# Taking the products of zeros out of the last part of linear attention

## The chip, the cores and the metric

The kernel runs on one Trainium2 chip, as one program on each of its 8 cores. The cores share no data: each computes its own stretch of tokens. Each core has TensorE (PE in the profile; PEld is its weight load), VectorE (DVE), ScalarE (ACT), GpSimd (POOL) and SyncE (SP). The metric is the device time in microseconds (us) of the slowest core.

## The reference

Two batches of 1024 tokens of width 128 go through linear attention and then through six layers of windowed attention and a gated feed-forward. All is f32.

```python
# linear attention: 16 heads of 8
K = X.reshape(B, L, H, d)
Q = rms_norm_multihead((X @ Wq.T).reshape(B, L, H, d), q_norm_w)
V = rms_norm_multihead((X @ Wv.T).reshape(B, L, H, d), v_norm_w)
W = jnp.cumsum(jnp.einsum('blhd,blhe->blhde', K, V), axis=1)
out = jnp.einsum('blhd,blhde->blhe', Q, W).reshape(B, L, D)
...
x = x + _layernorm(linear_attention(_layernorm(x)))
...
# six layers, each:
x = attn_layer(shift_tokens(x), Wqkv[i], q_scale[i], k_scale[i], Wo[i]) + x
x = ffn_layer(shift_tokens(x), ln_g[i], ln_b[i], W1[i], b1[i], W2[i], b2[i]) + x
...
# in attn_layer: 16 heads of 64, window 32
q, k, v = jnp.split(x @ Wqkv, 3, -1)
q, k = rotary(l2norm(q) * qs), rotary(l2norm(k) * ksc)
out = local_attention(q, k, v)
```

## The kernel before, in words

Tokens are tiled in blocks of 128, one token on each partition. Each batch is split over four cores; a core gets 384 tokens of output (three blocks) and one block before them (the halo), and for linear attention also the four blocks ahead of those.

The program is two blocks of engine code, one after the other, with a barrier of all five engines between them (`L220` is the branch at the end of the first). In each block every engine has a list of calls written out by hand, which sets its order; semaphores say what it waits for.

The first block, `linear_attention`, normalises and projects x, forms outer products of keys and values (`outer`), sums them over the tokens with a triangular matrix on TensorE (`sum_outer`, L343), keeps a running state for the earlier blocks (`add_state` L329, kept by VectorE at L561), reads it out (`read_state`, L352), and lastly adds the result to x, normalises it (`xm`, made on GpSimd at L678 and scaled by ScalarE at L464) and transposes it (`turn_mixed`, L368; ScalarE copies the transpose to `x0T`, L469).

The second block, `layers`, starts with ScalarE making `xs` out of `x0T` (L1206, L1207). Then TensorE projects it to k, q and v (L899): six products of 128x512 in a row for the first token block, each seen as two MATMUL records. ScalarE squares k and q (L1227) and copies v (`vtok`, L1238), VectorE turns them (`rot`, L1486, L1498), GpSimd adds and scales; TensorE transposes the result (L911), and so on.

At some places TensorE is given products of zeros (`idle`, which calls `keep_awake`, L162): a matrix of zeros in bf16 with itself, 384 or 512 columns, whose result nobody reads. They are written into a bank of PSUM that is free at that point. `filler16` is that matrix. The program begins with 26 of them. Four groups stand in the last part of `linear_attention`, written to the bank of `ps_sums(2)`; the wait on `sums_weighed` ahead of the first makes sure that VectorE has read that bank. Eleven more stand in `layers` ahead of the first transposes of k.

Of the kernel before, what the change touches and what calls it, by code (L numbers as in the profile page):

```python
# [22 lines left out]
P = 128  # L23
# [134 lines left out]
def keep_awake(pe, kept, dst, count):  # L158

    wide = dst.shape[1] // P  # L160
    for _ in range(count):
        pe.matmul(dst, kept.filler16[:, :], bcast(kept.filler16[:, :], 1, wide), start=True, stop=True,  # L162
                  skip_group_check=True)
# [47 lines left out]
def linear_attention(nc, x_in, wqv_in, lin_w_in, square_in, weights, kept, x1, x0T, xT, square, center_w, eps):  # L211
# [8 lines left out]
    with ExitStack() as ctx:  # L220
# [3 lines left out]
        def sem(name):  # L224
            return ctx.enter_context(nc.semaphore(name))
# [23 lines left out]
        def ps_qv(i):  # L249
            return large[:, i * 512:(i + 1) * 512].rearrange("p (n d) -> p n d", n=PB)[:, :, cols(i)]  # L250

        def ps_sums(f):
            return large[:, (f % 2) * 1024:(f % 2 + 1) * 1024]
# [4 lines left out]
        def cols(i):  # L258

            return slice(0 if i < WHOLE else P, 2 * P)  # L260

        def heads(i):
# [9 lines left out]
        outer_ready, sums_done, sums_weighed, reduced = (  # L272
            sem("outer_ready"), sem("sums_done"), sem("sums_weighed"), sem("reduced"))
# [10 lines left out]
        @block.sync  # L284
        def _(sp):
            for i in range(PARTS):
                at = (PREFIX + i * PB) % LB * P
                sp.dma_start(x[:, part(i), :], x_in[at:at + PB * P, :].rearrange("(n p) d -> p n d", p=P))\
                  .then_inc(x_loaded[i], 16)

            sp.wait_ge(x_loaded[PARTS - 1], 16)
            weights.load_tables(sp)
            for layer in range(2):
                weights.load_wqkv(sp, layer)
                weights.load_wo(sp, layer)
                weights.load_w1(sp, layer)
                weights.load_w2(sp, layer)

        @block.tensor
        def _(pe):  # L300
            def idle(count, dst=ps_filler):
                keep_awake(pe, kept, dst, count)

            def turn_keys(i):
                pe.wait_ge(norm_x.done, i + 1)
                if i >= 2:
                    pe.wait_ge(keysT_copied, i - 1)
                for k in range(PB):
                    last = pe.transpose(ps_turn[i % 2][:, k * P:(k + 1) * P], xn[:, i * PB + k, :], ident)
                last.then_inc(keysT_done, 1)  # L310

            def project(i):
                if i == 0:
                    pe.wait_ge(w_loaded, 32)
                pe.wait_ge(keysT_copied, i + 1)
                for k in range(PB):
                    last = pe.matmul(ps_qv(i)[:, k, :], xnT[:, i * PB + k, :], wqv[:, cols(i)], start=True, stop=True)
                last.then_inc(qv_done, 1)

            def turn_queries(i):  # L320
                pe.wait_ge(keysT_copied, PARTS)
                pe.wait_ge(qv_weighted, i + 1)
                for k in range(PB):
                    last = pe.transpose(ps_turn[i % 2][:, k * P:(k + 1) * P], qv[:, i * PB + k, 0:P], ident)
                last.then_inc(queriesT_done, 1)

            def add_state(s, first, signal):

                inst = pe.matmul(ps_state, xn[:, s, :], qv[:, s, P:2 * P], start=first, stop=True,  # L329
                                 skip_group_check=True)  # L330
                if signal:
                    inst.then_inc(state_done, 1)

            def sum_outer(f):

                pe.wait_ge(outer_ready, f + 1)
                if f < 2:
                    pe.wait_ge(qv_scaled, 2 * (f + 1))
                else:
                    pe.wait_ge(sums_weighed, 2 * (f - 1))  # L340
                flat = outer[:, f % 2, :, :, :].rearrange("p h e d -> p (h e d)")
                for c in range(2):
                    pe.matmul(ps_sums(f)[:, c * 512:(c + 1) * 512], causal, flat[:, c * 512:(c + 1) * 512],  # L343
                              start=True, stop=True).then_inc(sums_done, 1)

            def read_state(f):

                pe.wait_ge(state_kept, f + 1)
                pe.wait_ge(queriesT_copied, f // PB + 1)
                if f >= 1:  # L350
                    pe.wait_ge(out_added, f)
                pe.matmul(ps_out, qT[:, f, :], state[:, f % 2, :], start=True, stop=True).then_inc(out_done, 1)  # L352

            def add_prefix():
                pe.wait_ge(qv_weighted, PARTS)
                for s in range(FULL, LB):
                    add_state(s, s == FULL, s == LB - 1)

            def add_block(f):
                pe.wait_ge(state_kept, f)  # L360
                add_state(f - 1, False, True)

            def turn_mixed(f):
                pe.wait_ge(norm_m.done, f + 1)
                pe.wait_ge(queriesT_copied, WHOLE)
                if f >= 2:
                    pe.wait_ge(x0T_copied, f - 1)
                pe.transpose(ps_turn[f % 2][:, 0:P], xm[:, f, :], ident).then_inc(x0T_done, 1)  # L368

            pe.wait_ge(filler_set, 1)  # L370
            idle(26)
            pe.wait_ge(c_loaded, 16)
            turn_keys(0)
            idle(2)
            project(0)
            idle(1)
            turn_keys(1)
            turn_keys(2)
            idle(2)
            project(1)  # L380
            project(2)
            turn_keys(3)
            idle(2)
            project(3)
            turn_queries(0)
            idle(3)
            sum_outer(0)
            idle(8)
            sum_outer(1)
            add_prefix()  # L390
            turn_queries(1)
            add_block(1)
            read_state(0)
            sum_outer(2)
            add_block(2)
            read_state(1)
            sum_outer(3)
            add_block(3)
            read_state(2)
            pe.wait_ge(sums_weighed, 6)  # L400
            idle(10, ps_sums(2)[:, 0:3 * P])
            read_state(3)
            idle(6, ps_sums(2)[:, 0:3 * P])
            turn_mixed(0)
            idle(10, ps_sums(2)[:, 0:3 * P])
            turn_mixed(1)
            turn_mixed(2)
            idle(6, ps_sums(2)[:, 0:3 * P])

        @block.scalar  # L410
        def _(act):
# [1539 lines left out]
```

## Time and profile before

| | |
|---|---|
| runs shown | 477.37, 446.21 and 449.33 us, median 449.33 |
| profiled execution, its own time | 445.95 us |
| span of the slowest core in it (core 3) | 444.2 us |
| spans of cores 0, 1, 4, 5 | 426.3, 425.9, 426.6, 426.0 us |
| spans of cores 2, 3, 6, 7 | 443.2, 444.2, 444.1, 444.0 us |

The profile shows one execution. Spans run from a core's first instruction to its last. PEclk is the clock that TensorE was granted, as a part of its full speed of 2.4 GHz, a mean over the stretch. Busy times of TensorE are of pipelined products, whose modelled ends overlap.

### The profile page before, as it was taken

How to read it: one execution, taken by the hardware profiler on the slowest of the kernel's cores; microseconds unless marked ns; L12 is line 12 of the kernel's file. 1: busy time of each engine (PE TensorE's matmuls, PEld its weight loads, DVE VectorE, ACT ScalarE, POOL GpSimd, SP SyncE). 2: the span in 40 equal slices, each digit the busy share in tenths (PEclk: the TensorE clock that was granted, in tenths of full speed). 3: DMA queues.
4: the chain of work that ended last, by engine and by line, in shares of the span. 5: the costliest groups of instructions: out<-in, count | busy, mean ns of one | idle time of the engine just before them, and what ended most of it. 6: DMA issues, size and time to landing. Idle time of an engine off the chain costs nothing.

```text
span 444.2 us, 11654 instructions; the slowest of 8 cores (425.9 to 444.2 us)
## 1 busy us (share of the span) xinstructions
PE 418.6 (94%) x4220; PEld 294.1 (66%) x4220; DVE 317.9 (72%) x782; ACT 306.3 (69%) x690; POOL 288.1 (65%) x279
## 2 busy tenths in 40 slices
PE   8888999999999999999999999999999999998995
PEld 4453467677777767676767676676777667666773
DVE  3893868676767675758786877878696787877543
ACT  4358443567666676768787877778787777876565
POOL 7795889656565656565765668686666868665300
PEclk9999888888888888889999999999999999999999
DMA  5991550323624423634425373336625133150500
GB/s 95 263 307 33 95 91 6 60 38 55 185 41 103 105 40 60 180 61 105 87 37 109 132 143 82 64 65 173 115 80 96 31 69 67 29 97 4 96 1 18
DMA packets 94062, 39.08 MB, mean 88 GB/s; under 512 B 82104, under 2 KB 92086, under 8 KB 93238
## 3 DMA queue, kind: packets, MB, share of 16 engines
q1 hardware_dynamic: 93574, 37.82, 38.9%
q10 hardware_dynamic: 432, 0.52, 0.9%
q8 instruction: 34, 0.56, 0.5%
q14 instruction: 22, 0.18, 0.1%
HBM read 18.21 MB, written 0.20 MB: 41 GB/s over the span
## 4 chain that ended last, share of the span: by engine, by line
PE 78%; ACT 8%; issue 3%; DVE 2%; POOL 0%; ACTq 0%; DVEq 0%; POOLq 0%
PE tile L899 23%; PE tile L911 13%; PE tile L955 9%; PE tile L970 9%; PE pm_a L992 9%; PE pm_a L1021 5%; PE pm_b L1038 3%; ACT pT L1261 2%; PE tile L949 2%; PE pm_a L998 2%; PE pm_b L1021 2%; PE pm_b L1009 1%; ACT xs L1277 1%; ACT squares L1227 1%; DVE mid L1594 1%
## 5 line engine op out<-in xcount | busy, mean ns | idle before, releaser
L899 PE MATMUL tile<-wqkv,xs 128*128 128x512 f32 x228 | 123.1, 641 | 1.7 <-ACT xs L1207 0.9
L1802 POOL TENSOR_TENSOR squares<-squares 128x512 f32<-128x512 f32 x76 | 76.1, 1002 | 65.5 <-ACT squares L1227 62.5
L1809 POOL TENSOR_TENSOR rot<-rot,root 128x512 f32<-128x512 f32 x76 | 76.9, 1042 | 51.7 <-DVE root L1532 51.6
L1791 POOL TENSOR_TENSOR rot<-rot,rot_sin 128x512 f32<-128x512 f32 x76 | 94.6, 1273 | 2.7 <-DVE rot_sin L1498 2.7
L1486 DVE TENSOR_TENSOR rot<-tile,table 128x512 f32<-128x512 f32 x76 | 52.0, 686 | 34.0 <-ACT squares L1227 29.9
L1498 DVE TENSOR_TENSOR rot_sin<-tile,table 128x256 f32<-128x256 f32 x152 | 56.5, 414 | 0.1
L899 PEld LDWEIGHTS tile<-wqkv,xs 128*128 128x128 f32 x228 | 38.8, 203 | 17.9 <-issue 13.7
L911 PEld LDWEIGHTS tile<-square,probs 128*128 128x128 f32 x304 | 36.1, 146 | 21.2 <-issue 15.0
L911 PE MATMUL tile<-square,probs 128*128 128x128 f32 x304 | 46.3, 289 | 2.7 <-ACT probs L1248 1.0
L911 PEld LDWEIGHTS tile<-square,rot 128*128 128x128 f32 x304 | 38.3, 152 | 13.2 <-issue 9.7
L911 PE MATMUL tile<-square,rot 128*128 128x128 f32 x304 | 46.0, 289 | 1.0 <-ACT attnT L1268 0.7
L1227 ACT ACTIVATE squares<-tile 128x512 f32<-128x512 f32 x76 | 43.4, 593 | 4.5 <-PE tile L899 4.3
L992 PEld LDWEIGHTS pm_a<-attnT,wo 128*128 128x128 f32 x304 | 38.2, 203 | 11.0 <-issue 11.0
L970 PE MATMUL tile<-vwin,pT 128*32 128x128 f32 x1216 | 40.0, 286 | 4.7 <-ACT pT L1261 4.7
L955 PE MATMUL tile<-kT,qT 128*32 128x128 f32 x1216 | 43.6, 287 | 0.0
L970 PEld LDWEIGHTS tile<-vwin,pT 128*32 128x32 f32 x1216 | 34.6, 114 | 9.8 <-issue 8.8
L992 PE MATMUL pm_a<-attnT,wo 128*128 128x128 f32 x304 | 40.4, 290 | 0.1
L955 PEld LDWEIGHTS tile<-kT,qT 128*32 128x32 f32 x1216 | 32.8, 114 | 11.0 <-issue 11.0
L1268 ACT ACTIVATE attnT<-tile 128x512 f32<-128x512 f32 x38 | 22.4, 598 | 19.8 <-PE tile L911 18.3
L1333 ACT ACTIVATE gate<-pm_a,b 128x128 f32<-128x128 f32 (+1 forms) x36 | 13.2, 366 | 28.6 <-PE pm_a L1021 28.6
L1587 DVE TENSOR_TENSOR probs<-tile,rinv 128x512 f32<-128x512 f32 x38 | 26.2, 691 | 9.3 <-issue 5.3
L1557 DVE TENSOR_REDUCE rowmax<-tile 128x8 f32<-128x512 f32 x38 | 26.0, 685 | 7.9 <-PE tile L955 7.5
(150 smaller groups left out, 702.5 us busy)
## 6 DMA issues: line engine op xcount, KB each, us to landing
vwin<-vtok SPq DMA_DIRECT2D x114, 128.0 KB, 2.9
wqkv<-in_wqkv SPq DMA_DIRECT2D x6, 1536.0 KB, 9.0
vwin<-vtok SPq DMA_DIRECT2D x76, 64.0 KB, 2.2
wo<-in_wo SPq DMA_DIRECT2D x6, 512.0 KB, 4.5
w<-in_w SPq DMA_DIRECT2D x6, 341.0 KB, 3.2
scales<-in_scales SPq DMA_DIRECT2D x1, 768.0 KB
w<-in_w SPq DMA_DIRECT2D x12, 64.0 KB
x<-in_x SPq DMA_DIRECT2D x4, 128.0 KB, 5.5
```

Source lines behind the costliest of these rows:

```text
L899: pe.matmul(dst[:, c * 512:(c + 1) * 512], xs1[:, n % 2, :], wqkv[:, layer % 2, k * INNER + c * 512:k * INNER + (c + 1) * 512], start=True ...
L911: last = pe.transpose(dst[:, f * P:(f + 1) * P], src[:, f * P:(f + 1) * P], ident)
L955: last = pe.matmul(pair[rows, :, :], qT[:, u, f, rows], kT[:, f, :, before(n, w):before(n, w) + 2 * WIN], start=False, stop=True, skip_gro ...
L970: last = pe.matmul(dst[rows, 2 * f * DH:2 * (f + 1) * DH], pT[:, u, f, rows], vwin[:, u, w, f, :, :], start=True, stop=True)
L992: last = pe.matmul(p_wo, wo[:, layer % 2, f, :], attnT[:, f, :], start=(f == 0), stop=(f == FT - 1))
L1021: last = pe.matmul(p_up[t][0:rows, half * P:(half + 1) * P], w1[:, layer % 2, half * FF + at:half * FF + at + rows], xn2[:, :], start=True ...
L1227: act.activation(squares[:, k, c * 512:(c + 1) * 512], tile(use, n)[:, c * 512:(c + 1) * 512], ACT.Square).then_inc(S[f"{use}_squared"], 1)
L1486: dve.tensor_tensor(rot[:, n % 2, k, heads_of(half), :, :].rearrange("p h a d -> p h (a d)"), tile(use, n)[:, bank(half)].rearrange("p (h ...
L1498: dve.tensor_tensor(rot_sin[:, k, heads_of(half), a, :], v[:, :, 1 - a, :], bcast(sin, 1, HEADS // 2), ALU.mult).then_inc(S[f"{use}_turned ...
L1791: pool.tensor_tensor(r, r, rot_sin[:, k, heads_of(half), :, :].rearrange("p h a d -> p (h a d)"), ALU.add)\
L1802: pool.tensor_tensor(kept_part, kept_part, added_part, ALU.add).then_inc(S[f"{use}_folded"], 1)
L1809: pool.tensor_tensor(r, r, bcast(root[:, n % 2, heads], 2, DH), ALU.mult)\
```

## The change

Four groups of products of zeros, 32 in all, and the wait on `sums_weighed` ahead of them are taken out of TensorE's list. The 26 at the start of the program, the smaller groups after them, and those in `layers` stay. Nothing else is changed; what stands behind the change moves up by five lines, so that L899 of before is L894 of after.

```diff
@@ -397,15 +397,10 @@
             sum_outer(3)
             add_block(3)
             read_state(2)
-            pe.wait_ge(sums_weighed, 6)
-            idle(10, ps_sums(2)[:, 0:3 * P])
             read_state(3)
-            idle(6, ps_sums(2)[:, 0:3 * P])
             turn_mixed(0)
-            idle(10, ps_sums(2)[:, 0:3 * P])
             turn_mixed(1)
             turn_mixed(2)
-            idle(6, ps_sums(2)[:, 0:3 * P])
 
         @block.scalar
         def _(act):
```

On TensorE, from the last state read to the barrier, this is what stands in a row, before (-) and now (+). L352 reads the state, L368 transposes `xm`, L162 are the products of zeros, L220 is the branch into the second block.

```order
-L352 MATMUL ps_lin_small<-state,qT_lin 128x128
-L162 MATMUL ps_lin_large<-filler 128x384 x10
-L352 MATMUL ps_lin_small<-state,qT_lin 128x128
-L162 MATMUL ps_lin_large<-filler 128x384 x6
-L368 MATMUL ps_lin_small<-square,xm 128x128
-L162 MATMUL ps_lin_large<-filler 128x384 x10
-L368 MATMUL ps_lin_small<-square,xm 128x128 x2
-L162 MATMUL ps_lin_large<-filler 128x384 x6
+L352 MATMUL ps_lin_small<-state,qT_lin 128x128 x2
+L368 MATMUL ps_lin_small<-square,xm 128x128 x3
 L220 UNCONDITIONAL_BRANCH
```

The reads of the state and the transposes keep their order; only the groups between and behind them are gone.

## Rows read from the trace of the kernel before

**Rows 1.** Spans and mean granted clock of each core.
```profile
core 0: 426.3 us, clock 0.999
...
core 2: 443.2 us, clock 0.930
core 3: 444.2 us, clock 0.931
core 4: 426.6 us, clock 0.999
```

**Rows 2.** Core 3 by stretches: length, busy PE PEld DVE ACT POOL, PEclk, DMA.
```profile
43.00:44.00 1.00, 0.78 (x3) 0.14 (x1) 1.00 (x4) 0.98 (x3) 0.97 (x2) 0.89 0.00 0
44.00:45.00 1.00, 0.66 (x2) 0.36 (x3) 1.00 (x3) 0.46 (x2) 1.00 (x2) 0.81 0.00 0
...
204.00:205.00 1.00, 1.00 (x8) 0.73 (x6) 0.17 (x2) 0.98 (x2) 0.00 (x0) 0.90 0.56 169
205.00:206.00 1.00, 1.00 (x33) 0.81 (x32) 1.00 (x3) 0.99 (x3) 0.00 (x0) 1.00 0.00 0
```

**Rows 3.** Timeline of PE, core 3: start, us, what, count, idle before and its end.
```profile
29.27 1.79 PE L162 MATMUL ps_lin_large<-filler 128*128 128x384 bf16 x10
31.68 0.49 PE L352 MATMUL ps_lin_small<-state,qT_lin 128*128 128x128 f32 x2 [0.62 <-DVE state L561]
32.01 1.14 PE L162 MATMUL ps_lin_large<-filler 128*128 128x384 bf16 x6
33.34 0.33 PE L368 MATMUL ps_lin_small<-square,xm 128*128 128x128 f32 x1 [0.20 <-ACT xm L464]
33.51 1.79 PE L162 MATMUL ps_lin_large<-filler 128*128 128x384 bf16 x10
35.52 0.77 PE L368 MATMUL ps_lin_small<-square,xm 128*128 128x128 f32 x2 [0.22 <-ACT xm L464]
36.13 1.14 PE L162 MATMUL ps_lin_large<-filler 128*128 128x384 bf16 x6
38.21 5.44 PE L899 MATMUL tile<-wqkv,xs 128*128 128x512 f32 x12 [0.95 <-ACT xs L1207]
```

**Rows 4.** The projections L899 alone, core 0: stretch, busy PE, PEld, PEclk, DMA.
```profile
38.00:43.00 5.00, 5.00 (x12) 2.10 (x12) 1.00 0.00 0
43.00:48.00 5.00, 3.86 (x9) 1.36 (x8) 1.00 0.38 62
...
58.00:63.00 5.00, 2.62 (x6) 0.98 (x6) 1.00 0.57 99
98.00:103.00 5.00, 2.05 (x4) 0.60 (x4) 1.00 0.33 54
```

**Rows 5.** The page, core 3: busy times; the chain that ended last by engine.
```profile
PE 418.6 (94%) x4220; PEld 294.1 (66%) x4220; DVE 317.9 (72%) x782; ACT 306.3 (69%) x690; POOL 288.1 (65%) x279
...
PE 78%; ACT 8%; issue 3%; DVE 2%; POOL 0%; ACTq 0%; DVEq 0%; POOLq 0%
```

**Rows 6.** Timeline of ACT, core 3, around the barrier and the first projections.
```profile
36.33 0.28 ACT L469 ACTIVATE x0T<-ps_lin_small 128x128 f32<-128x128 f32 x1 [0.17 <-PE ps_lin_small L368]
37.53 0.31 ACT L1206 ACTIVATE xs<-x0T 64x128 f32<-64x128 f32 x1 [0.93 <-PEq L220]
...
40.53 2.04 ACT L1227 ACTIVATE squares<-tile 128x512 f32<-128x512 f32 x4
...
43.09 1.19 ACT L1238 ACTIVATE vtok<-tile 128x512 f32<-128x512 f32 x2
```

**Rows 7.** Core 3 by stretches, at the end of the program (columns of rows 2).
```profile
440.00:441.00 1.00, 0.29 (x2) 0.10 (x1) 0.49 (x2) 0.94 (x7) 0.00 (x0) 1.00 0.00 0
...
443.00:444.00 1.00, 0.00 (x0) 0.00 (x0) 0.00 (x0) 0.00 (x0) 0.00 (x0) 0.85 0.22 65
```

**Rows 8.** Timeline of PE at the start of the program, core 3, then core 2.
```profile
0.99 7.24 PE L162 MATMUL ps_lin_small<-filler 128*128 128x384 bf16 x26 [0.99 <-POOL filler L645]
...
1.00 6.37 PE L162 MATMUL ps_lin_small<-filler 128*128 128x384 bf16 x26 [1.00 <-POOL filler L645]
```

## The prediction

> **What bounds the kernel now.** I read four views, in this order. First the spans and clocks of the cores [rows 1], because the time is that of the slowest core. The reader is to see two groups: the slowest of cores 0, 1, 4 and 5 takes 426.6 us at a mean granted clock of 0.999, while cores 2, 3, 6 and 7 take 443.2 to 444.2 us at 0.93 (two cores of each group have their rows; the others are alike). All eight run the same program on equally large data, so 444.2 - 426.6 = 17.6 us of the time belong to a clock, not to work. Next the same core in narrow stretches [rows 2]: on core 3 the granted clock is full until some way into the stretch 43 to 44, then 0.81, and it is full again from within 204 to 205; the means of 0.89 and 0.90 put the edges near 43.4 and 204.5. That is about 161 us at 0.81, a single hold. The same engine runs the other 239 us of the program at full clock with the same layers, so it isn't the running load that holds the clock down; something around 43 us sets it off. Then TensorE's order of time [rows 3]: at 38.21 it starts twelve records (six projections of 128x512 in f32, two records each) that run 5.44 us without a gap, and the clock drops some 5.2 us after their start. Last, how dense these projections are on a core that was never held [rows 4]: they fill 5.00 of 5 us in 38 to 43 and 3.86 in 43 to 48, but only 2.62 in the densest stretch shown later and 2.05 in an ordinary one. The burst at the start of the layers is the densest work of the kernel, and with it comes the hold. Around it TensorE bounds the layers: it is 94% busy, VectorE 72%, ScalarE 69% and GpSimd 65%, and it makes up 78% of the chain that ended last [rows 5].
>
> **Part 1: the products of zeros go.** 10 + 6 + 10 + 6 = 32 of them leave TensorE. Ten take 1.79 us and six take 1.14 us, so one more costs (1.79 - 1.14) / 4 = 0.1625 us [rows 3]. All 32 are about 5.9 us of busy time. Of the first three groups nothing is on the path: behind each TensorE still waits, 0.62 us for the state of VectorE, 0.20 us and 0.22 us for the xm of ScalarE [rows 3]. The wait on `sums_weighed` goes too and nothing else needs it, since it only kept the products off a bank still being read. The last group is different. It runs to 36.13 + 1.14 = 37.27, whereas ScalarE has copied its last piece at 36.33 + 0.28 = 36.61 and then sits for 0.93 us until TensorE reaches the barrier between the two blocks [rows 6]. Without the group TensorE is through by 36.29 and ScalarE's copy is last, so the barrier can open 37.27 - 36.61 = 0.66 us earlier. Against it stands that three transposes may run at the half clock. Two of them took 0.77 us in a row [rows 3]; at worst they double, at best they don't change; I take 0.2 us of it. Part 1 gives 0.66 - 0.2, about **-0.5 us**, with -0.7 and +0.1 as its ends.
>
> **Part 2: the clock falls before the layers.** Without the products TensorE does from 29.27 to 38.21 only one product in two records (0.49 us) and three transposes (0.33 and 0.77 us), about 1.6 us of work in 8.9 us [rows 3]. What the trace shows of a quiet TensorE is the end of the program: the last product ends at about 440.3 and the mean clock of 443 to 444 is 0.85, so it fell there after some 3 us of nothing [rows 7]. A quiet that is broken five times by short records isn't shown anywhere. I take it that the clock falls to 1.2 GHz, the lower level, since the work left is nearer to nothing than to any stretch that kept the clock; the other end, that it stays at 2.4 GHz, is a rival below.
>
> How much that costs, the beginning of the program prices. There 26 of the products run back to back from a cold start, and take 7.24 us on core 3 and 6.37 us on core 2 [rows 8]. At full speed they would take 1.14 + 20 x 0.1625 = 4.39 us. A dense stream that starts at the half clock therefore loses 7.24 - 4.39 = 2.85 us on the slowest core and 6.37 - 4.39 = 1.98 on the quickest. The projections are as dense a stream and I take the slow value, 2.85 us, with 1.2 and 3.6 us as ends, since a stream may meet the rise earlier or later. Where does it land? The squares of k were waiting for ScalarE's own table load and start at 40.53, so k has some cover. v has nearly none: ScalarE takes up `vtok` at 43.09 and again at 43.7, straight behind the projections that end at 43.65, and TensorE's next projections wait for it [rows 3, 6]. VectorE is at 1.00 from 43 to 45 [rows 2] and catches nothing up. I leave 0.15 us for v's cover. The 11 products of zeros between this burst and the first transposes of k give nothing back: the transposes wait for a chain through ScalarE, VectorE and GpSimd that starts behind these same projections. Part 2 costs **+2.7 us**.
>
> **Part 3: does the hold come?** Both ends are in the trace. If it comes as before, nothing changes: 0 us. If it doesn't come, cores 2, 3, 6 and 7 run as 0, 1, 4 and 5 do: **-17.6 us** [rows 1]. The change halves the rate of the burst for its first 5 to 6 us, so 38 to 43 holds about 2.5 us' worth of full-rate projections, which is what later stretches of 5 us hold without a hold (2.62 and 2.05) [rows 4]. What stays is the tail: after the rise some 2 us of the burst are left, a gap for `vtok`, and the next eight records, together about the 3.86 us in 5 of [rows 4]. That is less than the 5.00 that went ahead of the hold and more than the 2.62 that did not bring one. The trigger lies between 2.62 and 5.00 and 3.86 is in the middle, so the rows alone are even; that the cores warm up at different moments (6.37 to 7.24 us) [rows 8] spreads the step over the chip and tips me to the side that it doesn't come.
>
> The row shows a granted clock of 0.81 a few us after all cores begin the dense burst, and full clock again at 204 to 205 under unchanged load [rows 2]. The Trainium skill ("TensorE: Matmul & The Clock Gate", Part 1, on the peak-current limiter) says that a die goes to 13/16 of its clock some 5 to 20 us after a third core on it starts dense products, for as long as the load lasts, and that all-zero operands don't set it off. By "as long as the load lasts" this change would gain nothing, as the layers' load stays; the trace disagrees on that point, with about 161 us of hold in 444 and four cores never held. On the zeros it agrees: the clock stayed at 1.00 through them.
>
> **The sum.** The profiled execution took 445.95 us, 1.8 us more than its span of 444.2. 445.95 - 0.5 + 2.7 - 17.6 = 430.55, so **430.5 us**. The median shown is 449.33 us, the lowest run 446.21, and the profiled one sits 0.8% under that median; 430.5 is 4.2% below the median and 3.5% below the lowest.
>
> **The rivals.** (1) The hold comes all the same, with the tail of the burst or a little later, and lasts as long as before: 445.95 + 2.2 = 448.2 us, and with the scatter of the runs shown (3.1 us between two of them) up to 452. For it speaks that all four executions shown took 446 us or more, so it comes dependably, and that the tail is denser than later work. Against it, the halved start. (2) The clock doesn't fall, because transposes and state reads keep it awake, so the change doesn't do what it says: the burst runs at full rate 0.66 us earlier and the hold follows, 445.3 us, and up to 449. (3) The other side: the burst's tail meets the rise from half to full clock and the hold comes later, and being later it is followed by a second one in the layers. A hold of about 161 us costs 17.6 us, so 445.95 + 2.2 + 17.6 = 465.8 us. The highest run of 477.37 us, 31 us above the lowest, can't be had with one hold and says that more than one happens. This decides as soon as the load of the layers alone, 2.05 to 2.62 us in 5, is enough on some core; in the profiled run it wasn't after 205.
>
> **How the numbers follow.** The forecast, no hold, has 0.48 and a range of its own of 429 to 433 us (the ends of Parts 1 and 2). Rival 1 has 0.31, rival 2 has 0.09, rival 3 with its like has 0.12. The likeliest single case gives the time, 430.5 us. The range must reach over rivals 1 and 2 to hold 8 in 10: 428.5 to 452.5 us, leaving out rival 3. Two per cent of 449.33 is 9 us, about what a measurement of this kernel can tell from no change: under 440.3 is faster, over 458.3 slower. Faster is 0.48, same 0.31 + 0.09 = 0.40, slower 0.12.
>
> **What the profile after would show.** Part 1: ScalarE's wait for TensorE's end of block shrinks from 0.93 to about 0.3 us, and the first projection starts near 37.7 on core 3. Part 2: a granted clock of 0.5 around the first projections on all cores, the burst some 8 us long instead of 5.44, rising to full some 5 to 6 us into it. Part 3: all eight cores near 1.00 after that and spans within 1% of each other, 428 to 430 us. It is wrong if the stretches after 44 us show 0.81 on any core (rival 1 or 3, by how long), or if the first projections still show 1.00 (rival 2).

## The result and the profile after

| | median | lowest | highest | executions |
|---|---|---|---|---|
| before | 447.77 us | 445.63 | 477.37 | 4 |
| changed | 438.92 us | 429.83 | 448.47 | 4 |

The changed kernel's four executions took 429.83, 446.27, 431.57 and 448.47 us. In two of them one pair of cores was still held at 0.81 of the clock (cores 2 and 3 at 446.27 us, 6 and 7 at 448.47), so the ratio of 0.9642, with a 95% interval of 0.9604 to 0.9679, sets the two executions without a hold against those of the kernel before, whose profiled one has both pairs held. So the gain of 3.6% is that of losing the hold, and half of the executions had it; the medians, 438.92 and 447.77 us, differ by 2.0%.

The profiled execution took 429.83 us at a span of 428.1. The cores' spans and clocks in it, against [rows 1]:

```profile
core 0: 426.8 us, clock 0.988
core 1: 427.0 us, clock 0.988
core 2: 427.4 us, clock 0.985
core 3: 427.9 us, clock 0.985
```

Cores 4 to 7 are alike (426.6 to 428.1). The two groups of before are gone: core 3 lost 444.2 - 427.9 = 16.3 us, core 0 gained 0.5. The same core 3 in stretches, columns as in [rows 2] and to be read against them:

```profile
32.00:33.00 1.00, 0.00 (x0) 0.00 (x0) 1.00 (x4) 1.00 (x5) 0.75 (x1) 1.00 1.09 331
33.00:34.00 1.00, 0.48 (x1) 0.18 (x1) 0.43 (x3) 0.94 (x6) 0.53 (x2) 0.57 1.05 346
42.00:43.00 1.00, 1.00 (x3) 0.48 (x2) 0.00 (x0) 0.00 (x0) 0.98 (x1) 0.50 0.00 0
43.00:44.00 1.00, 1.00 (x4) 0.38 (x3) 0.25 (x1) 0.60 (x1) 0.92 (x2) 0.81 0.00 0
44.00:45.00 1.00, 1.00 (x4) 0.52 (x3) 1.00 (x3) 0.83 (x3) 1.00 (x2) 1.00 0.00 0
204.00:205.00 1.00, 0.83 (x7) 0.59 (x5) 1.00 (x3) 0.96 (x3) 1.00 (x2) 1.00 0.63 104
```

The clock falls early in 33 to 34 and is back within 43 to 44 (that 0.81 is a mean of 0.5 and 1.0, the next row shows it). It stays at the half, 1.2 GHz, for some 10 us, of which the last six fall on the projections, and there is no 0.81 afterwards. TensorE's timeline on core 3, against [rows 3]:

```profile
31.50 0.49 PE L352 MATMUL ps_lin_small<-state,qT_lin 128*128 128x128 f32 x2 [2.25 <-DVE state L556]
33.16 0.48 PE L368 MATMUL ps_lin_small<-square,xm 128*128 128x128 f32 x1 [1.17 <-ACT xm L459]
35.33 0.92 PE L368 MATMUL ps_lin_small<-square,xm 128*128 128x128 f32 x2 [1.69 <-ACT xm L459]
37.53 8.31 PE L894 MATMUL tile<-wqkv,xs 128*128 128x512 f32 x12 [1.28 <-ACT xs L1202]
46.52 3.70 PE L894 MATMUL tile<-wqkv,xs 128*128 128x512 f32 x8 [0.58 <-ACT vtok L1233]
```

The waits that the zeros covered are now open (2.25 and 1.69 us), the three transposes take 1.40 us instead of 1.10, and the burst takes 8.31 us instead of 5.44, from a start at 37.53 instead of 38.21. ScalarE on the same core, against [rows 6]:

```profile
36.29 0.28 ACT L464 ACTIVATE x0T<-ps_lin_small 128x128 f32<-128x128 f32 x1 [0.17 <-PE ps_lin_small L368]
36.85 0.31 ACT L1201 ACTIVATE xs<-x0T 64x128 f32<-64x128 f32 x1 [0.28 <-PEq L220]
...
45.29 1.18 ACT L1233 ACTIVATE vtok<-tile 128x512 f32<-128x512 f32 x2
```

Its wait in front of the barrier is 0.28 us instead of 0.93, on all eight cores. `vtok` comes at 45.29 instead of 43.09: 2.2 us later, which is the delay with which the layers go on. On the page, which is now that of core 5, TensorE is busy for less time, since no core ran at 0.81 (answers to [rows 5]):

```profile
PE 393.8 (92%) x4188; PEld 276.0 (64%) x4188; DVE 317.0 (74%) x782; ACT 305.4 (71%) x690; POOL 288.2 (67%) x279
...
PE 75%; ACT 7%; issue 4%; DVE 4%; POOL 1%; ACTq 0%; DVEq 0%; POOLq 0%
```

That is 418.6 - 393.8 = 24.8 us less of TensorE, of which 5.9 are the zeros.

### The profile page after: what moved, and what is told of

It is laid out like the page before. It is cut to its first block, busy times and chain, and to the rows that moved or that the text cites. A ratio compares the mean times of both kernels' runs of the same rounds, so it can differ in the third digit from the quotient of the medians.

```text
span 428.1 us, 11590 instructions; the slowest of 8 cores (426.6 to 428.1 us)
## 1 busy us (share of the span) xinstructions
PE 393.8 (92%) x4188; PEld 276.0 (64%) x4188; DVE 317.0 (74%) x782; ACT 305.4 (71%) x690; POOL 288.2 (67%) x279
## 4 chain that ended last, share of the span: by engine, by line
PE 75%; ACT 7%; issue 4%; DVE 4%; POOL 1%; ACTq 0%; DVEq 0%; POOLq 0%
PE tile L894 22%; PE tile L906 11%; PE tile L950 9%; PE tile L965 8%; PE pm_a L987 8%; PE pm_a L1016 6%; PE pm_b L1033 3%; ACT pT L1256 2%; PE tile L944 2%; PE pm_a L993 2%; PE pm_b L1016 2%; PE pm_b L1004 2%; ACT xs L1272 1%; DVE mid L1589 1%; POOL rot L1804 1%
## 5 line engine op out<-in xcount | busy, mean ns | idle before, releaser
L894 PE MATMUL tile<-wqkv,xs 128*128 128x512 f32 x228 | 116.1, 610 | 2.0 <-ACT xs L1202 1.3
L1804 POOL TENSOR_TENSOR rot<-rot,root 128x512 f32<-128x512 f32 x76 | 76.9, 1043 | 40.4 <-DVE root L1527 40.3
L894 PEld LDWEIGHTS tile<-wqkv,xs 128*128 128x128 f32 x228 | 37.3, 195 | 18.0 <-issue 14.1
L906 PEld LDWEIGHTS tile<-square,probs 128*128 128x128 f32 x304 | 33.4, 140 | 22.2 <-issue 15.6
L906 PE MATMUL tile<-square,probs 128*128 128x128 f32 x304 | 43.8, 277 | 3.7 <-ACT probs L1243 1.0
L906 PE MATMUL tile<-square,rot 128*128 128x128 f32 x304 | 43.2, 275 | 2.1 <-ACT attnT L1263 0.7
L906 PEld LDWEIGHTS tile<-square,rot 128*128 128x128 f32 x304 | 35.7, 145 | 13.5 <-issue 8.9
L987 PEld LDWEIGHTS pm_a<-attnT,wo 128*128 128x128 f32 x304 | 35.4, 191 | 11.2 <-issue 11.2
L965 PE MATMUL tile<-vwin,pT 128*32 128x128 f32 x1216 | 37.6, 274 | 5.1 <-ACT pT L1256 5.1
L950 PE MATMUL tile<-kT,qT 128*32 128x128 f32 x1216 | 41.1, 276 | 0.0
L965 PEld LDWEIGHTS tile<-vwin,pT 128*32 128x32 f32 x1216 | 32.4, 110 | 9.8 <-issue 8.9
L1506 DVE COPY kT<-tile 64x512 f32<-64x512 f32 x38 | 26.4, 695 | 4.7 <-PE tile L906 3.4
```

Of the source, the lines that this page charges most:

```text
L894: pe.matmul(dst[:, c * 512:(c + 1) * 512], xs1[:, n % 2, :], wqkv[:, layer % 2, k * INNER + c * 512:k * INNER + (c + 1) * 512], start=True ...
L906: last = pe.transpose(dst[:, f * P:(f + 1) * P], src[:, f * P:(f + 1) * P], ident)
L950: last = pe.matmul(pair[rows, :, :], qT[:, u, f, rows], kT[:, f, :, before(n, w):before(n, w) + 2 * WIN], start=False, stop=True, skip_gro ...
L965: last = pe.matmul(dst[rows, 2 * f * DH:2 * (f + 1) * DH], pT[:, u, f, rows], vwin[:, u, w, f, :, :], start=True, stop=True)
L987: last = pe.matmul(p_wo, wo[:, layer % 2, f, :], attnT[:, f, :], start=(f == 0), stop=(f == FT - 1))
L1804: pool.tensor_tensor(r, r, bcast(root[:, n % 2, heads], 2, DH), ALU.mult)\
```

## The experiments

The theories. **A**: the hold is set off by the products of real numbers that the first burst of the layers makes at full clock; anything that thins them out avoids it. **B**: what avoids it is the light load ahead of the burst. **C**: it is the start of work at full clock as such, however thin and whatever the data. **D** (formed after the first runs): it takes all four engines at once.

An execution counts as held when it took over 440 us; none of the others took over 435. One of these others was held for a short time all the same: last_group_again at 433.08 us, with cores 4 to 7 at a mean clock of 0.97. How often that was, with the kernel before on the same chip beside it:

| chip | before | the kernels beside it |
|---|---|---|
| that of the result above | 4 of 4 | changed 2 of 4 |
| X | 6 of 7 | clock_back 4 of 6, spaced 0 of 4, real_tail 0 of 4, last_group 2 of 5 |
| Y | 11 of 11 | changed 4 of 8, zero_burst 0 of 4, long_burst 3 of 4, light_spacing 1 of 6 |
| Z | 0 of 29 | pe_alone 0 of 4, spaced_two 2 of 12, changed 1 of 8, last_group 2 of 10 |

Chip Z was a surprise: there the kernel before wasn't held once. What ran there says little on what sets off the hold, but all the more on what each kernel costs without one. And the holds that its neighbours did have there were of another kind: in all five (453.06, 461.49, 470.54, 472.89 and 473.11 us) the four cores of one die (0 to 3, or 4 to 7) were held together, at mean clocks of 0.84 to 0.91, where one hold of 161 us leaves 0.93. Elsewhere it was the pairs 2-3 and 6-7, and once 4-5 beside them (463.88 us, the kernel before on X).

The slowest core sets the time, so one held pair is enough. Counted by pairs the kernels differ more: of the two pairs in each execution the kernel before was held in 21 of 22 on Y and in 8 of 14 on X, the changed kernel in 4 of 16 on Y.

**clock_back**

```diff
+            keep_awake(pe, kept, pm_b[:, :], 20)
             project(0, 1, "k", 0)
```

> The changed kernel with 20 products of zeros (512 columns) ahead of the layers' first projections: the quiet stretch before them stays, the clock is brought back to full before they start. They start near 44.4 us instead of 37.3, some 7 us later. Theory A (the hold is set off by real products filling TensorE at full rate for about 5 us): the hold is back on cores 2, 3, 6 and 7 in most executions, time 445.95 + 6.8, about 452 to 453 us. Theory B (the light load of the stretch ahead of the burst is what avoids the hold): no hold, 428.8 + 1.8 + 5, about 435 us.

Six executions: 450.78, 450.88, 450.79, 450.92, 433.7, 434.15 us. The quiet stretch is as in the changed kernel, the clock is back at full by the burst, and four of six were held. TensorE of core 2, then its stretches:

```profile
37.13 6.34 PE L162 MATMUL pm_b<-filler 128*128 128x512 bf16 x20 [0.62 <-PEq L220]
43.31 5.46 PE L894 MATMUL tile<-wqkv,xs 128*128 128x512 f32 x12
```

```profile
46.00:47.00 1.00, 1.00 (x4) 0.45 (x3) 0.67 (x3) 0.66 (x2) 1.00 (x1) 1.00 0.00 0
47.00:48.00 1.00, 1.00 (x3) 0.38 (x2) 1.00 (x3) 0.99 (x3) 0.92 (x3) 0.97 0.00 0
48.00:49.00 1.00, 0.90 (x3) 0.16 (x1) 1.00 (x4) 0.84 (x3) 1.00 (x1) 0.81 0.00 0
```

The hold came at about 47.8, 4.5 us after the burst's start, with the burst moved by 6 us: it follows the burst, not the program's clock. Only the pair of cores 2 and 3 was held (448.8 and 449.0 us; the others 429.0 to 432.4). The quiet was there and the hold came, so quiet by itself doesn't keep it away. But four in six isn't shown to be more than the changed kernel's six in twelve, and it had one pair of two held where the kernel before often had both, so that the quiet counts for nothing isn't shown either.

**spaced**

```diff
             project(0, 1, "k", 0)
+            keep_awake(pe, kept, pm_b[:, :], 3)
             project(0, 1, "k", 1)
+            keep_awake(pe, kept, pm_b[:, :], 3)
...
```

> The kernel before, with all its products of zeros and so the full clock, and 3 more of them (512 columns, 0.22 us each) behind each of the first five projections of the layers: 15 in all, so that real products fill about 58% of the burst at full clock. Theory A (rate of real products): the hold is gone or rarer although the clock is never at a half; 445.95 - 17.6 + 3.2, about 431.5 us. Theory C (it is the work starting at the full clock, however spaced, or that all cores do so at the same moment): the hold stays, about 449 us.

432.78, 432.35, 432.66, 431.93 us: no hold in four, where the kernel before had six in seven (0 of 8 pairs against 8 of 14). The clock of core 2 is full throughout:

```profile
38.00:43.00 5.00, 5.00 (x16) 2.30 (x17) 1.66 (x5) 3.90 (x8) 2.20 (x4) 1.00 0.00 0
43.00:48.00 5.00, 4.42 (x15) 1.92 (x14) 4.06 (x10) 2.46 (x6) 4.92 (x6) 1.00 0.00 0
```

TensorE is as busy as before (5.00 of 5), but of it the projections are only 3.55:

```profile
38.00:43.00 5.00, 3.55 (x7) 1.42 (x8) 1.00 0.00 0
```

The half clock isn't needed. Thinning the real products at full clock does it too, as far as four executions can tell, within 1 us of the time that theory A gave.

**real_tail**

```diff
-            keep_awake(pe, kept, pm_b[:, :], 11)
+            for c in range(3):
+                pe.matmul(pm_b[:, :], xs1[:, 1, :], wqkv[:, 0, c * 512:(c + 1) * 512], ...)
```

> The changed kernel with the 11 products of zeros behind the first ten projections (2.54 us) replaced by 3 real products of 128x512 in f32 (about 2.7 us), whose results nobody reads: real products at full rate then run on for about 9 us after the clock has risen. Theory A with the rate over some 5 us as its trigger: the hold comes in more executions and on more cores than in the changed kernel, 447 to 449 us with it. If only the stretch of unbroken products at the very start matters: no more holds than in the changed kernel, 430 us when there is none.

430.49, 431.66, 430.77, 431.99 us, no hold. On core 3 of it, the kernel's own projections alone, in the stretch that follows the rise of the clock:

```profile
43.00:48.00 5.00, 4.31 (x11) 1.55 (x9) 1.00 0.05 9
```

4.31 of 5 us of real products at full clock, the added ones (2.74 us from 49.89) behind them, and nothing happens. So more work behind the burst didn't bring the hold back; whether it makes it rarer or not can't be told, since a kernel that is held half of the time goes four executions without one in one case of 16.

**last_group**

```diff
             turn_mixed(2)
-            idle(6, ps_sums(2)[:, 0:3 * P])
```

> The kernel before without the last group alone (6 products of zeros in front of the barrier). The clock stays full and the burst is untouched. By the sum: the barrier opens 0.66 us earlier and the hold stays, 445.3 us against 445.95, ScalarE's wait in front of the barrier 0.3 us instead of 0.93.

445.36, 429.13, 445.28, 429.03, 428.34 us. The held ones are where the sum put them (445.3), and ScalarE's wait is 0.28 us. The expectation that the clock stays and the hold with it failed. Core 2, then core 3 of an execution that wasn't held:

```profile
37.00:38.00 1.00, 0.88 (x2) 0.40 (x3) 0.14 (x1) 0.93 (x5) 0.86 (x2) 0.71 0.00 0
38.00:39.00 1.00, 1.00 (x3) 0.48 (x2) 0.02 (x1) 1.00 (x1) 0.00 (x0) 0.50 0.00 0
40.00:41.00 1.00, 1.00 (x2) 0.34 (x1) 0.85 (x2) 0.32 (x2) 0.00 (x0) 0.59 0.00 0
```

```profile
37.00:38.00 1.00, 0.73 (x2) 0.49 (x3) 0.00 (x0) 0.93 (x5) 1.00 (x2) 1.00 0.06 18
38.00:39.00 1.00, 1.00 (x3) 0.38 (x2) 0.16 (x1) 1.00 (x1) 0.01 (x1) 1.00 0.00 0
```

The six zeros had kept the clock on some cores: without them it fell for 3.4 us on core 2 and not on core 3. Without the group the clock fell near 37 to 38 on 10 of 24 cores (both profiles of this kernel and light_spacing's), with it on none of 40 (before, spaced, zero_burst, long_burst, pe_alone). Core 3 ran its whole burst at full clock (5.42 us from 37.27) and wasn't held. So a full-clock burst on one core doesn't suffice; whether it takes two cores at once, one profile can't show.

**after_again**

The changed kernel as it stands.

> The changed kernel once more, unaltered, for how often the hold comes: in its first four executions none, cores 2 and 3, none, cores 6 and 7. Theory A (rate of real products in the first burst) says rarer than before: in at most half of the executions, 430 to 431.5 us without it and 446 to 449 with it; the kernel before beside it in three quarters or more. If the changed kernel only had luck, it is held as often as the one before.

448.15, 449.06, 446.9, 429.8, 430.11, 431.34, 447.92, 431.84 us, against 445.55 to 448.58 in all eleven of the kernel before; the ratio of the four without a hold to these held ones is 0.9656 [0.9628, 0.9683]. Half are held again, each on cores 2 and 3 alone, and the profiled one too. Core 2, then core 6, which wasn't:

```profile
39.00:40.00 1.00, 1.00 (x3) 0.36 (x2) 0.00 (x0) 0.99 (x3) 0.00 (x0) 0.50 0.00 0
40.00:41.00 1.00, 1.00 (x3) 0.51 (x2) 0.72 (x2) 0.34 (x2) 0.00 (x0) 0.81 0.00 0
44.00:45.00 1.00, 0.42 (x3) 0.11 (x1) 1.00 (x3) 1.00 (x3) 1.00 (x2) 0.93 0.00 0
45.00:46.00 1.00, 1.00 (x2) 0.46 (x3) 1.00 (x4) 0.01 (x1) 1.00 (x1) 0.81 0.00 0
```

```profile
42.00:43.00 1.00, 1.00 (x2) 0.38 (x2) 0.00 (x0) 0.20 (x1) 1.00 (x1) 0.50 0.00 0
43.00:44.00 1.00, 1.00 (x3) 0.38 (x2) 0.50 (x1) 0.44 (x2) 0.92 (x3) 0.88 0.00 0
```

On core 2 the clock rose within 40 to 41 (there 0.81 is again a mean), so that 3.8 us of the burst ran at full clock; core 3 did likewise, 3.5 us of it together with core 2. On core 6 it rose past 43 with 2.4 us of the burst left. How much of the burst is thinned is settled anew in each execution, core by core.

**zero_burst**

```diff
-                pe.matmul(dst[...], xs1[:, n % 2, :], wqkv[...], ...)
+                of = (kT[:, 0, 0, 0:P], kT[:, 0, :, 0:256]) if n == 0 else (xs1[...], wqkv[...])
+                pe.matmul(dst[...], *of, ...)
```

> The kernel before with its full clock and its burst of six projections, but the projections of the first token block of every layer's list that fall on block 0 multiply zeros with zeros (k, q and v of that block are zero: the output for the tokens behind it leaves them out). Same instructions, same times. Theory A, that it is the current of real products: no hold, 445.95 - 17.6, about 428.5 us. If the hold comes of how TensorE is kept busy, whatever the data: held as before, 446 us.

430.38, 429.99, 429.87, 428.73 us: none of four held, where the kernel before was held in eleven of eleven. Core 2's burst has the same shape as before, and where the hold used to come the clock is full:

```profile
37.62 5.42 PE L901 MATMUL tile<-kT 128*128 128x512 f32 x12 [0.95 <-ACT xs L1207]
```

```profile
43.00:44.00 1.00, 0.42 (x3) 0.28 (x2) 1.00 (x3) 0.84 (x3) 1.00 (x2) 1.00 0.00 0
44.00:45.00 1.00, 1.00 (x3) 0.39 (x3) 1.00 (x3) 0.06 (x1) 1.00 (x2) 1.00 0.00 0
```

Same instructions, same times, same clock at the start; only the numbers are zero, here, in block 0 of the later layers, and in what the other engines make of them. Theory C is out. Whether the real numbers count in TensorE's products alone, or in the other engines' work on them too, this run doesn't part. By the Trainium skill ("TensorE: Matmul & The Clock Gate", Part 1, on the peak-current limiter) all-zero operands don't set off the limit: this run agrees.

**long_burst**

```diff
+            pe.wait_ge(S["staged1"], 1)
+            pe.wait_ge(weights.wqkv_loaded[0], parity_loads(0, 1))
+            for c in range(4):
+                pe.matmul(pm_b[:, :], xs1[:, 0, :], wqkv[:, 0, c * 512:(c + 1) * 512], ...)
             project(0, 1, "k", 0)
```

> The kernel before with four more real products of 128x512 (3.6 us, results unread) ahead of the first projections, so that the burst at full clock lasts 9 us instead of 5.4. Theory A: the hold comes in every execution, and no later after the start of the burst than 5 to 7 us, perhaps on more cores: 445.95 + 3.6, about 449.5 us, or 464 and more with two. If the length of the burst doesn't matter, held as often as the one before, and 432 us when not.

432.91, 448.84, 452.31, 449.34 us: three of four held, one hold each. "Every execution" and "more cores" failed. The one that wasn't held is the profiled one, and in it core 3 made real products at full clock for 3.5 + 5.3 us in a row:

```profile
37.54 3.70 PE L1045 MATMUL pm_b<-wqkv,xs 128*128 128x512 f32 x8 [0.96 <-ACT xs L1212]
41.08 5.31 PE L899 MATMUL tile<-wqkv,xs 128*128 128x512 f32 x12
```

Its neighbour, core 2, started at 39.66, 2.1 us later, since its clock had fallen at 11 us. The length of one core's burst doesn't decide, nor does that of two: cores 2 and 3 ran 6.7 us of it together, 6 and 7 7.2 us. By pairs the longer burst was held less often than the burst of the kernel before, 4 of 8 against 21 of 22. That doesn't fit A in its bare form. It would fit theory D, since in this kernel the other engines join only in the last part of the burst, but three of the four executions were held with that same order of work, and none of those was profiled.

**light_spacing**

As `spaced` with 1 instead of 3, and `last_group`'s edit.

> The kernel before without its last group of zeros (which opens the barrier 0.66 us earlier) and with a single product of zeros (512 columns, 0.22 us) behind each of the first five projections, so that real products fill some 80% of the burst at full clock. Theory A: the hold is rarer than before; without it 428.3 (last_group's best) + 1.1, about 429.4 us, a little under the changed kernel's 430.5. If it takes a burst as thin as 58% (spaced), it is held as often as last_group, 2 in 5.

447.59, 431.31, 429.85, 431.38, 431.44, 429.79 us: one of six held, beside eleven of eleven. The ratio of the other five to the held ones of before is 0.9652 [0.9625, 0.9679], the same as the changed kernel's. Holds are rarer than before; that they are rarer than the changed kernel's four in eight isn't shown. In this one too the clock fell near 37 on cores 2, 3 and 6, so spacing and fall can't be told apart.

**pe_alone**

```diff
+                if n == 0:
+                    act.wait_ge(S["v_proj"], 2)
                 act.wait_ge(S[f"{use}_proj"], 2 * n + c + 1)
```

> The kernel before, its burst at full clock and unbroken, but ScalarE takes up the first squares only once all six projections are done, so that ScalarE, VectorE and GpSimd stand nearly still during the burst and start some 3.1 us later (43.7 instead of 40.53). Theory A, the rate of TensorE's real products alone: held in most executions as the one before, 449 us. Theory D, that it takes TensorE, VectorE, ScalarE and GpSimd all busy at once (they are from 42.5 to 43.4, when the hold comes): not held, or rarely, 445.95 - 17.6 + 3.1, about 431.5 us.

433.58, 433.71, 433.63, 433.58 us, no hold, but on chip Z, where the kernel before had none either. It can't tell D from A. The time is 2 us over the 431.5 expected because the wait also opened a gap of 3.64 us behind the burst in which TensorE's clock fell, at 45.31 on core 3, with the next products at the half clock until 52.14:

```profile
45.00:46.00 1.00, 0.00 (x0) 0.00 (x0) 1.00 (x4) 0.96 (x4) 0.92 (x2) 0.66 0.00 0
47.00:52.00 5.00, 5.00 (x7) 1.88 (x7) 4.61 (x12) 1.19 (x2) 4.83 (x5) 0.50 0.67 116
```

**spaced_two**

As `spaced` with 2 instead of 3, `idle(6)` cut to `idle(3)`, and `idle(1)` behind `project(0)` of the first block made `idle(5)`.

> A version meant to be dependable: the kernel before with two products of zeros behind each of the first five projections (10 x 0.213 us, 2.1 us later), the last group cut from 6 to 3 (barrier some 0.5 us earlier, clock kept), and 4 more products of zeros in the wait behind the first projection of linear attention, where the clock of some cores fell at 11 us (cost 2.5 us on those). Theory A: never or hardly held, 445.95 - 17.6 - 0.5 + 2.1, about 430 us in every execution, 431 at most. If two are too few, held in some, 448 us.

Ten executions of 429.35 to 431.23 us, median of the twelve 430.31, as expected without a hold; two were at 453.06 and 470.54, both with all of cores 4 to 7 held. Against the kernel before, which had no hold on this chip, the ratio is 0.9999 [0.9981, 1.0016]. So the version isn't proof against the hold, and it beats neither kernel here; on a chip that holds it wasn't tried.

**after_third**

> The changed kernel, unaltered, for one more profile. If the hold needs both cores of a pair (2 and 3, or 6 and 7) at full rate together for some 3.5 us of the burst, as the two profiles of it so far show (3.5 us together: held; 1.9, 2.0 and 1.3 us: not held), this one agrees; if it doesn't, a held pair will have rises of the clock as late as 42.8 to 43.4.

429.95, 429.6, 429.57, 430.53, 431.27, 461.49, 430.03, 431.57 us. Ratio to the kernel before, both without a hold: 1.0007 [0.9987, 1.0027]. This is what the edit costs by itself, with both kernels free of the hold: nothing that can be measured. In the profile the pair 6 and 7 shared 3.1 us of the burst at full clock (41.9 to 45.0), and it was held, but late and briefly. Core 6:

```profile
50.00:51.00 1.00, 1.00 (x6) 0.45 (x5) 1.00 (x3) 0.75 (x4) 0.85 (x1) 0.94 0.98 179
51.00:52.00 1.00, 1.00 (x6) 0.39 (x5) 0.93 (x4) 0.39 (x2) 0.00 (x0) 0.81 0.97 167
54.00:55.00 1.00, 0.81 (x7) 0.66 (x6) 0.81 (x2) 0.81 (x3) 1.00 (x2) 0.97 1.05 210
```

Some 3.5 us instead of 161, and 5 us behind the burst. The rule of 3.5 us together, which the expectation set out, neither holds nor fails by that; a hold isn't always the long one.

**last_group_again**

> The kernel before without its last group of zeros, again. In its first five executions three were not held, and in the profiled one of those the clock fell late (37.4 to 38.2) on cores 2, 4 and 6 for 3.4 us. If that fall is what avoids the hold, and it comes on some executions only, about half are held: 445.3 us with, 428.3 to 429.1 without; a profile that is held has no fall on either core of the held pair, one that is not has a fall on at least one core of each of the pairs 2-3 and 6-7.

428.76, 429.03, 429.78, 429.68, 429.21, 472.89, 433.08, 428.87, 473.11, 429.39 us; ratio 0.9982 [0.9963, 1.0]. Seven of ten were without any hold, 433.08 being the short one, and in the profile the clock fell at 37 to 38 on cores 0, 2, 4 and 7, so on one of each pair; in the first profile it was cores 2, 4 and 6, and neither of 0 and 1. On this chip that proves nothing about the hold. The gain of 0.66 us that the last group should give fits: 429.21 is the median of the seven, 430.02 that of the kernel before, but the interval reaches to no difference.

## Why the prediction came out, point by point

**The time.** 430.5 us was forecast; the executions without a hold took 429.83 and 431.57, and the range of 428.5 to 452.5 holds all four and their median. The direction and the size of the ratio (0.958 forecast against the median, 0.965 against the lowest run, 0.9642 measured without a hold) came from one term, the 17.6 us of the hold. By medians the measured ratio is 0.980, and that the profiled execution was one of those without a hold was an even chance: since then it was six in twelve on chips that hold.

**Part 1**, -0.5 us: ScalarE's wait went from 0.93 to 0.28 us, the transposes took 0.30 us more, and core 3's burst started 0.68 us earlier (37.53 for 38.21). On the other cores it started between 1.5 us earlier and 0.4 us later, and 0.48 us earlier in the mean of the eight, as such starts scatter from one execution to the next; the wait in front of the barrier doesn't. Right. That nothing waits for the first three groups was right too.

**Part 2**, +2.7 us, was mis-sized, since its price was taken from the slowest of the cores at the start. The clock did fall, and the burst was longer by 8.31 - 5.44 = 2.9 us on core 3, as priced from the warm-up at the start; but on core 0 it took 7.21, 1.8 us more. The rise came between 40.7 and 43.4 on the eight cores, so my slow value was that of the slow cores only. By spans the sum of Parts 1 and 2 is 428.1 - 426.6 = 1.5 us between the slowest cores without a hold, not 2.2. Over many executions it is 430.28 against 430.02 (after_third). What may make up the difference is a cost that I hadn't seen in the kernel before: on a core whose clock falls at 11 us, in linear attention, everything behind comes 2 to 2.5 us later. It struck cores 1 and 7 of zero_burst, cores 2 and 6 of long_burst and core 6 of spaced:

```profile
11.00:12.00 1.00, 0.76 (x3) 0.52 (x4) 0.96 (x4) 1.00 (x6) 0.00 (x0) 0.50 0.44 106
```

That row is spaced, core 6; its first projection starts at 40.00, core 2's at 37.98. On other cores the clock fell late, at 405 to 409 us, and there too the slowest core was such a one (core 5 of last_group, core 1 of spaced_two). The metric is the slowest core, so one such core sets the time: 428.3 to 431.9 us are the executions of the kernel before without a hold. Only one of them per kernel was profiled, so how much of the difference this makes up isn't shown. In the profile that I had, no core had it. In after_third core 6 had it, and its burst met full clock sooner (6.89 us long instead of 8), which won back part of it.

**Part 3**, no hold, is the step that was right half of the time. In two of four and four of eight executions the hold came all the same, and the time was then 446.3 to 449.1 us, rival 1's 448.2. It came on one pair each time, but so it did in four of the six held executions of the kernel before on X. It is more precise to say that the change makes holds rarer: from 21 of 22 (all but chip Z) to 6 of 12 (where the changed kernel ran beside it, all 15 of the kernel before were held). The argument behind it was sound in kind and poor in measure. The burst of real products matters (zero_burst) and thinning it avoids the hold (spaced), but "2.62 to 5.00 in 5 us, 3.86 in the middle" isn't the threshold. The 5.00 of [rows 4] is itself that of core 0, which was never held, and 5.00 passed on core 3 of last_group and of long_burst too. And the tail of the changed kernel isn't at 3.86: on core 5 of the execution without a hold, the projections alone fill

```profile
44.00:49.00 5.00, 4.31 (x11) 1.63 (x10) 1.00 0.16 26
```

On cores 2 and 3 of after_again, which were held from 44.6 and 44.8 on, it is 4.31 to 4.32 of the 5 us from 40.4, about where their clock rose. The rate on one core doesn't part the held from the others. That the cores warm up at different moments, which only tipped my choice, may be nearer the point.

**The rivals.** "It comes dependably, since all four executions took 446 us or more" was true of the chips and not of the kernel: 0 of 29 on chip Z. Rival 2 (the clock doesn't fall) didn't happen in any of the three profiles of the changed kernel. Rival 3, a second hold, happened in none of the first four; 463.88 us in the kernel before on X, with cores 6 and 7 at a mean clock of 0.86 where one hold leaves 0.93, is what two holds would give (445.9 + 17.6 = 463.5); it wasn't profiled. The 461.49 us of after_third, 470.54 of spaced_two and 473 of last_group_again show long losses too, on all four cores of a die.

**What stays open.** Why one and the same kernel is held on one chip always and on another never. Why it is the pairs 2-3 and 6-7 on three chips and whole dies on Z. Whether the changed kernel owes its rarer holds to the half clock in the burst or to the quiet ahead of it. Whether the other engines must take part (theory D): pe_alone met the chip on which the kernel before isn't held. Whether two cores of a pair must run the burst at full clock together: for it speak the pairs that were held after 3.5 us or more together (both of the kernel before, 2-3 of clock_back and of after_again) and those not held with 2.2 us or less, or with one of the two at the half clock (changed, after_again, after_third, last_group); against it 6-7 of clock_back, not held with 3.6 us together, both pairs of long_burst with 6.7 and 7.2, and cores 0-1 and 4-5 of the kernel before, with 5.0 and 4.6. And whether a hold has fixed lengths: 161 us and 3.5 us were seen in profiles, and the mean clocks of chip Z ask for others.

The Trainium skill ("TensorE: Matmul & The Clock Gate", Part 1, on the peak-current limiter) puts the onset 5 to 20 us after dense products begin on a third core of a die. Here the long holds came 4.4 us (clock_back) to 7.4 us (after_again) after the start of the held core's burst and the short one after 12 to 13, and 0.81 is its 13/16. It lets the limit last as long as the load; here it ended after 161 us, and once after 3.5, under the same load. The measurement decides.

## What to carry to other kernels

Look at the clock of every core before the engines: 17.6 of 446 us came of a lower clock, not of more work or a wait. Where the clock drops to 0.81 a few us after a dense burst of real products that all cores start together, thin that burst (spacing it left no hold in 4 executions, the changed kernel's half clock left 6 in 12), and count in how many executions the drop comes instead of timing one. And ask for more than one chip: the medians of the same two kernels differ by 2.0% on one and by 0.06% on another.

## What the runs showed of the hardware

A hold at 0.81 of the clock lasted 160.3 to 161.2 us in three profiles, after which the same load ran at full clock; one lasted 3.5 us. In all four profiles it struck pairs of cores, 2-3 or 6-7 or both, and the two cores of a pair were held for the same time to 0.01 us. In executions without a profile it also struck cores 4-5 once, and on chip Z all four cores of a die. It depends on the numbers: with zeros in the burst there was none in four executions where the kernel before had eleven in eleven. Its coming depends on the chip (11 of 11, 6 of 7, 0 of 29).

Six products of zeros, 1.1 us of them in front of the barrier, decided on some cores whether the clock fell to the half (none of 40 cores with them, 10 of 24 without), and the moment at which it falls or rises differs from core to core of one execution by up to 2.7 us (40.7 to 43.4 for the rise of the changed kernel). The slowest of eight cores collects the worst of them.
